# Local-window attention inside a fused two-layer kernel: biases folded into centred weights, block sums from products of 128 columns

### Which function is being tuned?

```python
t = t + _L1_attn_ref(_ln_t(t), Wq, bq, Wk, bk, Wv, bv)

def _L1_attn_ref(x, Wq, bq, Wk, bk, Wv, bv):
    bs, halo = 256, 255
    W = bs + 2 * halo
    q, k, v = x @ Wq.T + bq, x @ Wk.T + bk, x @ Wv.T + bv
    k_pad, v_pad = (jnp.pad(a, ((0, 0), (halo, halo), (0, 0))) for a in (k, v))
    idx = (jnp.arange(S // bs) * bs)[:, None] + jnp.arange(W)[None, :]
    attn = jnp.einsum('bnqh,bnkh->bnqk', q.reshape(B, S // bs, bs, -1), k_pad[:, idx, :]) / sqrt(128)
    return jnp.einsum('bnqk,bnkh->bnqh', attn, v_pad[:, idx, :]).reshape(B, S, -1)
```

### Which lines change?

The key, value and query weights are centred over the channels (the mean over input channels is taken off), the bias divided by 128 is added to the centred key and value weights, and 1.0 is added to the offset of the layer norm: a normalised token sums to zero over channels, so the added ones bring out the bias. ScalarE stores each pair of keys and values by one copy of 512 columns. GpSimd masks one copy of the values, which now keeps only the edge token of each half block. A block's sums are four products of 128 columns: all keys (two, accumulated), the first key alone, the last key alone. VectorE adds the whole sum to three ring entries and then subtracts the edge products.

```diff
-        k3 = sb("k3", [P, 4, P])
-        v3 = sb("v3", [P, 4, 3, P])
+        kv3 = sb("kv3", [P, 4, 3, P])
...
-        CENTRE_AT = {first_slot(0) + 8 + 2 * i: i for i in range(3)}
+        CENTRE_AT = {first_slot(0) + 8 + 2 * i: i for i in range(5)}
...
                     nc.gpsimd.tensor_tensor(noff[:, :], nmean[0][:, :], s[3], ALU.mult).then_inc(offset_made, 1)
+                    pool.wait_ge(offset_made, 2 * m + 1)
+                    nc.gpsimd.tensor_scalar(noff[:, :], noff[:, :], 1.0, None, ALU.add).then_inc(offset_made, 1)
 
             def mask_edges(m):
                 pool.wait_ge(l1_kv_stored, 2 * m + 2)
-                for s in (0, 1):
-                    last = nc.gpsimd.tensor_tensor(v3[:, :, 2 * s, :], v3[:, :, 1, :],
-                                                   edges[:, s, :].unsqueeze(2).to_broadcast([P, 4, P]), ALU.mult)
-                last.then_inc(edges_masked, 1)
+                nc.gpsimd.tensor_tensor(kv3[:, :, 2, :], kv3[:, :, 1, :],
+                                        edges[:, 0, :].unsqueeze(2).to_broadcast([P, 4, P]), ALU.mult).then_inc(edges_masked, 1)
...
+            nc.gpsimd.tensor_tensor(edges[:, 0, :], edges[:, 0, :], edges[:, 1, :], ALU.mult).then_inc(edge_step, 1)
+            pool.wait_ge(edge_step, 1)
+            nc.gpsimd.tensor_scalar(edges[:, 0, :], edges[:, 0, :], -1.0, 1.0, ALU.mult, ALU.add).then_inc(edge_step, 1)
...
+            def l1_keys_values(m, i):
+                act.wait_ge(l1_kv_made, 2 * m + i + 1)
+                nc.scalar.activation(kv3[:, 2 * i:2 * i + 2, 0:2, :], ps0[:, :].rearrange("p (a b n) -> p a b n", a=2, b=2),
+                                     ACT.Copy).then_inc(l1_kv_stored, 1)
...
+            def store_biased():
+
+                dve.wait_ge(centred, 5)
+                v.scalar_tensor_tensor(wkv1_s[:, :], bkv1_s[:, :], 1.0 / C, ps2[:, 0:2 * P], ALU.mult,
+                                       ALU.add).then_inc(centred_stored, 1)
...
-            def l1_keys_values(m, i):
-                dve.wait_ge(l1_kv_made, 2 * m + i + 1)
-                kv = ps0[:, :].rearrange("p (a n) -> p a n", a=2)
-                v.tensor_tensor(k3[:, 2 * i:2 * i + 2, :], kv[:, :, 0:P],
-                                bkv1_s[:, 0:P].unsqueeze(1).to_broadcast([P, 2, P]), ALU.add)
-                v.tensor_tensor(v3[:, 2 * i:2 * i + 2, 1, :], kv[:, :, P:2 * P],
-                                bkv1_s[:, P:2 * P].unsqueeze(1).to_broadcast([P, 2, P]), ALU.add).then_inc(l1_kv_stored, 1)
-
             def add_windows(m, i):
...
+                every, first_key, last_key = (ps0[:, part * P:(part + 1) * P] for part in range(3))
+                behind, own, ahead = (mst[:, ring_slot(m, i + part), :] for part in range(3))
                 if m % NCH == 0 and i == 0:
-                    for part in (1, 2):
-                        last = v.tensor_copy(mst[:, ring_slot(m, i + part), :], ps0[:, part * P:(part + 1) * P])
-                    last.then_inc(window_added, 1)
-                    return
-                first = ring_slot(m, i)
-                if first + 1 < WR:
-                    have = mst[:, first:first + 2, :].rearrange("p a n -> p (a n)")
-                    v.tensor_tensor(have, ps0[:, 0:2 * P], have, ALU.add)
+                    v.tensor_copy(own, every)
+                elif ring_slot(m, i) + 1 < WR:
+                    have = mst[:, ring_slot(m, i):ring_slot(m, i) + 2, :]
+                    v.tensor_tensor(have, every.unsqueeze(1).to_broadcast([P, 2, P]), have, ALU.add)
                 else:
-                    for part in (0, 1):
-                        have = mst[:, ring_slot(m, i + part), :]
-                        v.tensor_tensor(have, ps0[:, part * P:(part + 1) * P], have, ALU.add)
-                v.tensor_copy(mst[:, ring_slot(m, i + 2), :], ps0[:, 2 * P:3 * P]).then_inc(window_added, 1)
+                    v.tensor_tensor(behind, every, behind, ALU.add)
+                    v.tensor_tensor(own, every, own, ALU.add)
+                v.tensor_copy(ahead, every).then_inc(window_step, 1)
+                dve.wait_ge(window_step, 2 * m + i + 1)
+                if m % NCH or i:
+                    v.tensor_tensor(behind, behind, last_key, ALU.subtract)
+                v.tensor_tensor(ahead, ahead, first_key, ALU.subtract).then_inc(window_added, 1)
...
             def l1_keys_values(m, i):
                 pe.wait_ge(normed, m + 1)
+                pe.wait_ge(centred_stored, 5)
...
-                for u in range(2):
-                    last = mm(ps0[:, 0:3 * P], k3[:, 2 * i + u, :],
-                              v3[:, 2 * i + u, :, :].rearrange("p a n -> p (a n)"), start=(u == 0), stop=(u == 1))
+                first, second = 2 * i, 2 * i + 1
+                mm(ps0[:, P:2 * P], kv3[:, first, 0, :], kv3[:, first, 2, :], start=True, stop=True)
+                mm(ps0[:, 0:P], kv3[:, first, 0, :], kv3[:, first, 1, :], start=True, stop=False)
+                mm(ps0[:, 0:P], kv3[:, second, 0, :], kv3[:, second, 1, :], start=False, stop=True)
+                last = mm(ps0[:, 2 * P:3 * P], kv3[:, second, 0, :], kv3[:, second, 2, :], start=True, stop=True)
                 last.then_inc(block_summed, 1)
```

More of the change, by code:

```diff
@@ L163, in conv_attn_hybrid_kernel @@
         offset_made, scaled, norm_turned, normed = (sem(n) for n in ("offset_made", "scaled", "norm_turned", "normed"))
+        edge_step, window_step = sem("edge_step"), sem("window_step")
         centred, centred_stored = sem("centred"), sem("centred_stored")
@@ L402, in _ @@
             pool.wait_ge(consts_loaded, CONSTS)
+            nc.gpsimd.tensor_tensor(edges[:, 0, :], edges[:, 0, :], edges[:, 1, :], ALU.mult).then_inc(edge_step, 1)
+            pool.wait_ge(edge_step, 1)
+            nc.gpsimd.tensor_scalar(edges[:, 0, :], edges[:, 0, :], -1.0, 1.0, ALU.mult, ALU.add).then_inc(edge_step, 1)
+            pool.wait_ge(edge_step, 2)
             pool.wait_ge(consts_made, 6)
@@ L503, in ln_scale @@
             def ln_scale(m):
-                act.wait_ge(offset_made, m + 1)
+                act.wait_ge(offset_made, 2 * m + 2)
                 for u in range(4):
@@ L535, in store_centred @@
                 act.wait_ge(centred, i + 1)
-                dst = ew_s[:, 4 * i:4 * i + 4, :].rearrange("p a n -> p (a n)") if i < 2 else rw_s[:, :]
+                dst = ew_s[:, 4 * i:4 * i + 4, :].rearrange("p a n -> p (a n)") if i < 2 else (rw_s, wq1_s)[i - 2][:, :]
                 nc.scalar.activation(dst, ps2[:, 0:dst.shape[1]], ACT.Copy).then_inc(centred_stored, 1)
@@ L552, in side @@
                         ln_store(n - 1)
+                    if j in (7, 8):
+                        l1_keys_values(n - 1, j - 7)
                     if j == 9:
@@ L583, in _ @@
                     query_high(QUERY_AT[slot])
-                if slot in CENTRE_AT:
+                if slot in CENTRE_AT and CENTRE_AT[slot] < 4:
                     store_centred(CENTRE_AT[slot])
@@ L830, in side @@
                         ln_seed(0, n - 1)
-                    if j in (7, 8):
-                        l1_keys_values(n - 1, j - 7)
                     if j in (10, 11):
@@ L865, in _ @@
                     value_low(*VALUE_AT[slot])
+                if slot in CENTRE_AT and CENTRE_AT[slot] == 4:
+                    store_biased()
                 if slot in STAT_AT:
@@ L1037, in centre @@
                     pe.wait_ge(centred_stored, i)
-                src = ew_s[:, 4 * i:4 * i + 4, :].rearrange("p a n -> p (a n)") if i < 2 else rw_s[:, :]
+                src = ew_s[:, 4 * i:4 * i + 4, :].rearrange("p a n -> p (a n)") if i < 2 else (rw_s, wq1_s, wkv1_s)[i - 2][:, :]
                 mm(ps2[:, 0:src.shape[1]], y[:, 0:P], src, start=True, stop=True).then_inc(centred, 1)
```

### Where does the old version spend its time?

How to read it: one execution, slowest core, us unless ns; L and a number is a source line. 1 busy time by engine, 2 the same in 40 slices (tenths; PEclk the granted TensorE clock), 3 DMA queues, 4 the chain that set the end, 5 groups by cost and what they waited for, 6 DMA issues and landing times.

```text
span 2160.3 us, 34936 instructions
## 1 busy us (share of the span) xinstructions
PE 2012.6 (93%) x11812; PEld 1281.8 (59%) x11903; DVE 1795.9 (83%) x3204; ACT 1600.7 (74%) x3122; POOL 682.2 (32%) x1704
## 2 busy tenths in 40 slices
PE   3889999999999999999999999999999999999876
PEld 1555566655666666665666666665566666666542
DVE  4888888897888888888888898888788888888834
ACT  3788877778777777788677888777787777788720
POOL 0122233332233333332233333333333333333332
PEclk9999999999999999999999999999999999999997
DMA  2698888776788878786678777787667877777810
GB/s 68 130 173 164 159 153 153 148 134 121 141 153 151 148 146 152 147 154 135 121 140 153 151 154 151 152 151 132 119 131 147 149 149 140 144 147 146 155 32 15
DMA packets 1083173, 297.47 MB, mean 138 GB/s; under 512 B 1068156, under 2 KB 1070684, under 8 KB 1082996
## 3 DMA queue, kind: packets, MB, share of 16 engines
q1 hardware_dynamic: 1080224, 293.94, 72.5%
q10 hardware_dynamic: 2772, 1.31, 0.2%
HBM read 18.35 MB, written 8.39 MB: 12 GB/s over the span
## 4 chain that ended last, share of the span: by engine, by line
PE 61%; DVE 18%; ACT 7%; DMA 6%; issue 6%; POOL 1%; SPq 0%; DVEq 0%; POOLq 0%; ACTq 0%
PE psS L958 18%; PE ps L1060 10%; DVE probs L706 7%; PE psO L976 7%; PE psO L978 7%; PE psO L977 7%; DMA turned_p<-split 6%; DVE split L716 5%; PE ps L1014 3%; ACT probs L461 2%; PE ps L1004 2%; PE ps L1056 2%; ACT split L472 2%; PE ps L997 1%; PE ps L1032 1%
## 5 line engine op out<-in xcount | busy, mean ns | idle before, releaser
L461 ACT ACTIVATE probs<-psS,nb,sc 128x1024 f32<-128x1024 f32 x512 | 614.8, 1201 | 235.8 <-DVE probs L706 234.2
L706 DVE TENSOR_SCALAR_CACHE_REDUCE probs<-psS,nsc 128x1024 bf16<-128x1024 f32 x512 | 655.0, 1279 | 146.2 <-PE psS L958 142.8
L716 DVE SCALAR_TENSOR_TENSOR split<-probs,weight,split 128x1024 f16<-128x1024 f32 x512 | 660.0, 1289 | 27.8 <-ACT split L472 21.7
L976 PE MATMUL psO<-turned_p,vh 128*128 128x256 f16 x2048 | 558.7, 273 | 34.3 <-DMA turned_p<-split 32.3
L472 ACT ACTIVATE split<-probs,weight 128x1024 f16<-128x1024 f32 x512 | 585.4, 1143 | 5.4 <-DMA turned_p<-split 2.0
L978 PE MATMUL psO<-turned_p,vl 128*128 128x256 f16 x2048 | 558.8, 273 | 0.0
L977 PE MATMUL psO<-turned_p,vh 128*128 128x256 f16 x2048 | 558.7, 273 | 0.0
L958 PE MATMUL psS<-kh,qh 128*128 128x512 f16 x1024 | 304.9, 379 | 10.4 <-ACT probs L461 7.9
L958 PE MATMUL psS<-kh,ql 128*128 128x512 f16 x1024 | 304.6, 379 | 0.0
L958 PE MATMUL psS<-kl,qh 128*128 128x512 f16 x1024 | 304.6, 379 | 0.0
L976 PEld LDWEIGHTS psO<-turned_p,vh 128*128 128x128 f16 x2048 | 200.8, 98 | 127.0 <-ACT zg L479 36.0
(11 more groups left out here) (175 smaller groups left out, 2433.2 us busy)
## 6 DMA issues: line engine op xcount, KB each, us to landing
h<-x_in SPq DMA_DIRECT2D x32, 256.0 KB, 3.9
turned_p<-split SPq DMA_TRANSPOSE x512, 4.3
tt<-x_in SPq DMA_DIRECT2D x32, 256.0 KB, 3.8
out<-ob SPq DMA_DIRECT2D x32, 256.0 KB, 3.3
ew_s<-expert_w ACTq DMA_DIRECT2D x1, 512.0 KB
wkv_s<-l_wkvT ACTq DMA_DIRECT2D x1, 128.0 KB
bkv_s<-l_bkv_rows ACTq DMA_DIRECT2D x1, 128.0 KB
turned_p<-c_sel ACTq DMA_DIRECT2D x1, 96.0 KB
```

The source lines that it names most:

```text
L461: nc.scalar.activation(probs[:, k % RP, :], bank("scores", k), ACT.Exp, scale=sc[:, :], bias=nb[:, t % 2, g:g + 1], accum_out=rowsum[:, t ...
L706: v.tensor_scalar(probs[:, k % RP, 0:KG // 2].bitcast(bf16), bank("scores", k), nsc[:, :], None, ALU.mult, ALU.min, accum_out=nb[:, t % 2, ...
L716: v.scalar_tensor_tensor(split[:, k % RH, 1, :], probs[:, k % RP, :], weight[:, t % 2, g:g + 1], split[:, k % RH, 0, :], ALU.mult, ALU.sub ...
L976: mm(dst, vh[:, kt, :], high, start=(kt == 0), stop=False)
```

### How long did it take before?

| what | before |
|---|---|
| time, median of 3 (lowest to highest) | 2163.72 us (2162.27 to 2164.16) |
| the profiled execution's own time; its span | 2162.18 us; 2160.3 us |
| mean granted TensorE clock, share of full | 0.991 |
| TensorE busy | 2012.6 us, 93% |
| VectorE busy | 1795.9 us, 83% |
| ScalarE busy | 1600.7 us, 74% |
| GpSimd busy | 682.2 us, 32% |
| chain that ended last | TensorE 61%, VectorE 18%, ScalarE 7%, DMA 6%, issue 6% |

### What was expected?

TensorE, then VectorE from the window sums on, was taken to bound each tile. TensorE's saving and the moved bias additions counted nothing; added VectorE work of 1.0 us over 32 tiles gave 32 us, so 2196 us, range 2164 to 2210.

### Did it help?

Change in run time: +1.0%.

The changed kernel takes 2185.74 us (median of 4, 2184.78 to 2187.25) against 2163.17 us for the kernel before in the same comparison: a ratio of 1.0105, 95% interval 1.0087 to 1.0122, which is 22.6 us or 1% slower, clear of the noise. The profiled execution took 2185.97 us, its span 2184.1 us.

A forecast was written before the change was run, and what follows sets the result against it.

The forecast's parts named there:

- VectorE carries the chain from the window sums on: In each tile, from window sums through maxima, gate steps and splits to the transposing DMA, VectorE is late, not TensorE.
- the added VectorE work is worth about 1.0 us a tile: At the window sums, two subtractions and a semaphore step add about 0.5 us a block, 1.0 us a tile.
- TensorE's earlier end helps little: At the block products, 0.87 us a tile (28 us) is freed, but VectorE's 1.29 us split precedes each window sum anyway.
- every one of 32 tiles loses the same: Over the whole kernel, each tile grows by about 1.0 us: 32 x 1.0 = 32 us.
- the wait for the transposed tile would grow by what TensorE saves: At the value product behind the transposing DMA, TensorE's wait grows by its saving, put at 0.87 us a tile.
- moving the bias additions to ScalarE moves nothing: VectorE's 54 us of additions become 64 ScalarE copies; ScalarE has room and VectorE waited there, so the end stays.
- The way to the other side: At the window step, VectorE freed of additions absorbs the subtractions; TensorE's 28 us come through, 2136 us; faster had chance 0.17.

### Why was the prediction right?

The main cause: each window sum gained two subtractions and a wait on VectorE, in the stretch where VectorE alone sets when the tile goes on. Without them the changed kernel took 2154.05 us instead of 2185.74 us, so they cost 31.7 us, about 1.0 us in an ordinary tile. What the change saves elsewhere pays back 9 us of that, which leaves a loss of 22.6 us. The forecast was 2196 us, 32 us slower: the direction and the mechanism were right, and the size of one term was not.

- **That VectorE carries the chain from the window sums on** was right. Before the change, the chain ran from the second window sum through gate steps, maxima and splits to a transposing DMA. After it, the way from one maximum to the next over both window sums is 8.64 us instead of 7.80 us, and the result of an ordinary tile comes later by the same 0.84 us.
- **That the added VectorE work is worth about 1.0 us a tile** was right: from maximum to maximum it is 8.64 us with the subtractions and 7.59 us without. Each of the two subtractions of a window sum is worth 0.20 us, and the wait ahead of them 0.12 us: 0.52 us a sum, where 0.5 us were forecast.
- **That TensorE's earlier end helps little** was right in kind and left out of the sum. The forecast had 0.87 us of TensorE's time freed a tile, none of it felt, since a split on VectorE comes before each window sum. Before the second sum of the tile that held; the first sum did wait for TensorE a little in the kernel before, and starts 0.19 us sooner now. With the freed TensorE columns filled again by two more products of 128 columns a block the changed kernel took 2194.93 us, so they are worth 9.2 us, or 0.25 us in an ordinary tile. This is the mis-sized term: it was put at nothing in the 32 us. The 31.7 us that the subtractions cost less 9.2 us are 22.5 us, close to the 22.6 us measured; the 3.6 us of the bias half, below, have no place in that sum, so it closes to a few us only. What was freed was itself a little less than forecast: a block sum took 1.29 us of TensorE before and 0.89 us after, so 0.80 us a tile.
- **That every one of 32 tiles loses the same** was too simple. Eleven tiles lose 0.81 to 0.85 us each; the others, the widest of them three tiles behind the start of an image, run from a gain of 0.9 us to a loss of 2.2 us, and the last four add 1.6 us together. With 0.84 us for 32 tiles the sum would be 27 us; 22.6 us were measured. What makes the uneven steps was not tested.
- **That the wait for the transposed tile would grow by what TensorE saves** was wrong. That wait went from 32.3 to 30.9 us. TensorE stood instead at the attention product, whose wait for the scaled window matrix rose from 7.8 to 34.4 us. TensorE's saving is only part of the cause: with the subtractions left out this wait is 9.3 us although TensorE ends early, and with TensorE's columns put back it is 18.8 us.
- **That moving the bias additions to ScalarE moves nothing** was right within 4 us. With the folded biases and ScalarE's copies alone, and block sums as before, the kernel took 2167.16 us, against 2163.57 us, and tiles 15 to 17 kept their step within 0.03 us: VectorE's wait for scores rose from 142.8 to 193.9 us as its additions went. Where the 3.6 us come from was not settled. The other half alone, the new block sums with VectorE's bias additions kept, took 2183.53 us and so carries nearly all of the loss.
- **The way to the other side**, VectorE freed of the bias additions and so early enough to absorb the subtractions, did not come about. In both kernels VectorE waits 1.21 us for TensorE's scores right before the stretch of the tile that was read, so time freed ahead of that point was not carried into it.

### What carries over to other kernels?

An engine's busy share does not tell where its time counts: VectorE lost 54 us of additions where it then waited for TensorE, gained subtractions and waits of 0.52 us a window sum, about 33 us in 64 sums, where it alone set the pace, and the kernel became slower. Before moving work between engines, find the last wait ahead of each stretch. Here, what was freed before that wait was lost, and what was added after it was paid almost in full: 31.7 us.

### What did the runs show of the hardware?

**A wait between two VectorE instructions costs something when they are short.** In the changed kernel the copy of 128 columns started at 1253.73 us, the subtraction behind a semaphore wait at 1254.05 us, and the next subtraction, with no wait between, at 1254.25 us: 0.32 us against 0.20 us, so the wait costs 0.12 us a window sum. It is the same all over the trace: 0.31 to 0.32 us with the wait and 0.20 to 0.21 us without, in all 60 window sums that make both subtractions; and with the subtractions and the wait left out, the next instruction starts 0.19 to 0.20 us behind the same copy. The Trainium skill, "VectorE: DVE Perf Modes", section "The DRAIN you can't avoid", says of eight copies that a semaphore after each cost nothing extra. It does not say whether the next copy waited for it; where the next instruction does wait, as here, the trace shows a cost.

**A column in fp32 products of 128 columns cost TensorE hardly more than one in products of 384.** Timelines of TensorE, first block sum of the tile (start us, us, instruction). Before:

```profile
1242.05 1.46 PE L1014 MATMUL ps<-v,k 128*128 128x384 f32 x4
1243.34 0.38 PE L958 MATMUL psS<-kh,qh 128*128 128x512 f16 x1
```

After:

```profile
1252.10 0.39 PE L1027 MATMUL ps<-kv 128*128 128x128 f32 x2
1252.32 0.39 PE L1028 MATMUL ps<-kv 128*128 128x128 f32 x2
1252.55 0.39 PE L1029 MATMUL ps<-kv 128*128 128x128 f32 x2
1252.77 0.39 PE L1030 MATMUL ps<-kv 128*128 128x128 f32 x2
1252.99 0.38 PE L970 MATMUL psS<-kh,qh 128*128 128x512 f16 x1
```

Each fp32 product of 128 columns, two records in the trace, starts 0.22 to 0.23 us behind the last. In the kernel before, the next product starts 1.29 us behind the start of the block sum, so two products of 384 columns took 0.215 us for each 128 columns. The Trainium skill, "Perfetto Trace Analysis", section "Optimizing Tensor Performance", calls larger matmuls more efficient than smaller ones. The trace agrees by 4%: with two more products a block put into the changed kernel, six products of 128 columns took 1.34 us, where two of 384 took 1.29 us.
